# Mixture-of-experts stage in 29 tiles of 384 rows in place of 23 tiles of 512

### Which function is being tuned?

```python
def _L1_ffn_ref(x, Wg, W1, W2):          # D_MODEL 128, D_FF 512, 8 experts, top 2
    router_logits = jnp.einsum('bsd,de->bse', x, Wg)
    top_logits, top_idx = jax.lax.top_k(router_logits, TOP_K)
    top_w = jax.nn.softmax(top_logits, axis=-1)
    combine = jnp.sum(jax.nn.one_hot(top_idx, E, dtype=x.dtype) * top_w[..., None], axis=-2)
    xt = x.reshape(B * S, D)
    cw = combine.reshape(B * S, E)
    out = jnp.zeros_like(xt)
    for e in range(E):
        h = jax.nn.silu(xt @ W1[e]) @ W2[e]
        out = out + cw[:, e:e + 1] * h
...
t = t + _L1_ffn_ref(_ln_t(t), L1_ffn_Wg, L1_ffn_W1, L1_ffn_W2)
```

### What does the change do?

The expert stage's tile has a size of its own, `ET` = 384 rows (`EG` = 3 groups of 128), where it had used `CH` = 512. `TILES` becomes 29 and a region `CAP` = 11 x 384 = 4,224 rows; the blanks, the list of steps (11 for an expert in place of 8), the row loads, all tiles of the stage, its banks, and the number of scatters for a tile follow.

```diff
 NE = 8
-CAP = TOK
-TILES = (2 * TOK + NE * (CH - 1)) // CH
-SPARE = TILES - 2 * TOK // CH
+ET = 3 * P
+EG = ET // P
+STEPS_PER = -(-TOK // ET)
+CAP = STEPS_PER * ET
+TILES = (2 * TOK + NE * (ET - 1)) // ET
+SPARE = TILES + 2 * TOK // -ET
...
 def blank_expert(eng, x_slots, blank, e):
-    first, n = (e * CAP, CAP // CH) if e < NE else (NE * CAP, SPARE)
-    dst = x_slots[first:first + n * CH].rearrange("(k p j) f -> p k (j f)", p=P, j=G)
-    rows = blank[:, :, :].rearrange("p j f -> p (j f)").unsqueeze(1).broadcast_to([P, n, G * ROW])
+    first, n = (e * CAP, STEPS_PER) if e < NE else (NE * CAP, SPARE)
+    dst = x_slots[first:first + n * ET].rearrange("(k p j) f -> p k (j f)", p=P, j=EG)
+    rows = blank[:, :, :].rearrange("p j f -> p (j f)").unsqueeze(1).broadcast_to([P, n, EG * ROW])
     return eng.dma_start(dst, rows)
...
-    past = sb("past", [NE, NE], BF16, ctx)
+    past = sb("past", [NE, STEPS_PER], BF16, ctx)
...
-    z_h, z_l = k_stack[:, 0, 0:2], k_stack[:, 0, 2:4]
-    hid_h, hid_l = k_stack[:, 0, 4:8], k_stack[:, 1, 0:4]
+    z_h, z_l = k_stack[:, 0, 0:2, 0:ET], k_stack[:, 0, 2:4, 0:ET]
+    hid_h, hid_l = k_stack[:, 0, 4:8, 0:ET], k_stack[:, 1, 0:4, 0:ET]
...
-    ps_h, ps_z, ps_y, ps_t = bank[0:4], bank[4], bank[5:7], bank[7]
+    ps_h, ps_z, ps_y, ps_t = ([b[:, 0:ET] for b in banks] for banks in (bank[0:4], bank[4:5], bank[5:7], bank[7:8]))
+    ps_z, ps_t = ps_z[0], ps_t[0]
...
-            src = x_slots[bass.ds(at, CH)].rearrange("(p j) f -> p (j f)", p=P)
+            src = x_slots[bass.ds(at, ET)].rearrange("(p j) f -> p (j f)", p=P)
...
         for t in range(NB):
             pool.wait_ge(y_ready, t + 1)
-            for j in range(G):
+            for j in range(EG):
...
         def turn_z(t):
             pe.wait_ge(rows_in[t % XR], 16 * (t // XR + 1))
             need(pe, z_ready, t)
-            for j in range(G):
+            for j in range(EG):
...
         def turn_y(t):
             pe.wait_ge(y_kept, t + 1)
             need(pe, y_ready, t)
-            for j in range(G):
+            for j in range(EG):
```

More of the change, by code:

```diff
@@ L91, in conv_attention @@
         e_high = sb("e_high", [P, 2, CH], F32R, ctx)
-        count8 = sb("count8", [P, 4, NE], I32, ctx)
+        count8 = sb("count8", [P, 2, NE], I32, ctx)
+        step_no = sb("step_no", [NE, STEPS_PER], I32, ctx)
         tile_no = sb("tile_no", [NE, TILES], I32, ctx)
@@ L239, in _ @@
             pool.wait_ge(blank_steps, 1)
-            pool.iota(blank[:, :, ID_AT:ID_AT + 1].bitcast(I32), [[0, G], [1, 1]], base=2 * TOK, channel_multiplier=0
+            pool.iota(blank[:, :, ID_AT:ID_AT + 1].bitcast(I32), [[0, EG], [1, 1]], base=2 * TOK, channel_multiplier=0
                       ).then_inc(blank_steps, 1)
@@ L265, in _ @@
             pool.iota(count8[:, 1, :], [[CAP, NE]], base=0, channel_multiplier=0).then_inc(const_steps, 1)
-            pool.iota(count8[:, 2, :], [[CH, NE]], base=0, channel_multiplier=0).then_inc(const_steps, 1)
+            pool.iota(step_no[:, :], [[ET, STEPS_PER]], base=0, channel_multiplier=0).then_inc(const_steps, 1)
             pool.iota(tile_no[:, :], [[1, TILES]], base=0, channel_multiplier=0).then_inc(const_steps, 1)
-            pool.iota(tile_rows[:, :], [[CH, TILES]], base=0, channel_multiplier=0).then_inc(const_steps, 1)
+            pool.iota(tile_rows[:, :], [[ET, TILES]], base=0, channel_multiplier=0).then_inc(const_steps, 1)
             pool.iota(row_no[:, :], [[0, 1]], base=0, channel_multiplier=1).then_inc(const_steps, 1)
@@ L279, in _ @@
             pool.tensor_copy(consts["first_row"][:, :], count8[:, 1, :]).then_inc(const_steps, 1)
-            pool.tensor_copy(consts["steps_of"][:, :], count8[0:NE, 2, :]).then_inc(const_steps, 1)
+            pool.tensor_copy(consts["steps_of"][:, :], step_no[:, :]).then_inc(const_steps, 1)
             pool.tensor_copy(consts["tile_no"][:, :], tile_no[:, :]).then_inc(const_steps, 1)
@@ L1558, in _ @@
         dve.wait_ge(list_steps, 1)
-        with nc.allow_low_precision(reason="counts of at most eight"):
+        with nc.allow_low_precision(reason="counts of at most eleven"):
             nc.vector.tensor_reduce(n_tiles[:, :], past[:, :], AX.X, ALU.add).then_inc(list_steps, 1)
         dve.wait_ge(list_steps, 2)
-        nc.vector.tensor_scalar(consts["list_cols"][:, 1:2], n_tiles[:, :], -float(CH), float(CAP), ALU.mult, ALU.add
+        nc.vector.tensor_scalar(consts["list_cols"][:, 1:2], n_tiles[:, :], -float(ET), float(CAP), ALU.mult, ALU.add
                                 ).then_inc(list_steps, 1)
@@ L1875, in experts @@
     NB = TILES
-    last_row = NE * CAP + (SPARE - 1) * CH
+    last_row = NE * CAP + (SPARE - 1) * ET
     w_up = pad_h[:, 0:2 * WR * CH].rearrange("p (r n f) -> p r n f", r=WR, n=2)
     w_down = q_stack[:, :].rearrange("p b h f -> p (b h) f").rearrange("p (r n) f -> p r n f", r=WR)
-    x_rows = f32(pad_l[:, 0:XR * G * ROW]).rearrange("p (r j f) -> p r j f", r=XR, j=G)
-    z_h, z_l = k_stack[:, 0, 0:2], k_stack[:, 0, 2:4]
-    hid_h, hid_l = k_stack[:, 0, 4:8], k_stack[:, 1, 0:4]
+    x_rows = f32(pad_l[:, 0:XR * EG * ROW]).rearrange("p (r j f) -> p r j f", r=XR, j=EG)
+    z_h, z_l = k_stack[:, 0, 0:2, 0:ET], k_stack[:, 0, 2:4, 0:ET]
+    hid_h, hid_l = k_stack[:, 0, 4:8, 0:ET], k_stack[:, 1, 0:4, 0:ET]
     spare = virt[:, :].rearrange("p n h w -> p (n h w)").rearrange("p (n f) -> p n f", n=NCH)
-    hid, y_t = spare[:, 0:FB], spare[:, FB:FB + 2]
-    y_rows = spare[:, FB + 2:FB + 4].rearrange("p r (j f) -> p r j f", j=G)
+    hid, y_t = spare[:, 0:FB, 0:ET], spare[:, FB:FB + 2, 0:ET]
+    y_rows = spare[:, FB + 2:FB + 4, 0:ET].rearrange("p r (j f) -> p r j f", j=EG)
     y_homes = (f32(k_stack[:, 0]).rearrange("p a f -> p (a f)"), f32(pad_h[:, 0:TOK]))
@@ L1922, in load_rows @@
             if t >= XR:
-                sp.wait_ge(y_placed[t % 2], 16 * G * ((t - XR) // 2 + 1))
+                sp.wait_ge(y_placed[t % 2], 16 * EG * ((t - XR) // 2 + 1))
             at = entry(1, t, last_row)
-            src = x_slots[bass.ds(at, CH)].rearrange("(p j) f -> p (j f)", p=P)
+            src = x_slots[bass.ds(at, ET)].rearrange("(p j) f -> p (j f)", p=P)
             sp.dma_start(x_rows[:, t % XR].rearrange("p j f -> p (j f)"), src).then_inc(rows_in[t % XR], 16)
@@ L1960, in _ @@
                 load_rows(t + AHEAD)
-        sp.wait_ge(y_placed[0], 16 * G * ((NB + 1) // 2))
-        sp.wait_ge(y_placed[1], 16 * G * (NB // 2))
+        sp.wait_ge(y_placed[0], 16 * EG * ((NB + 1) // 2))
+        sp.wait_ge(y_placed[1], 16 * EG * (NB // 2))
         both = y_slots[:, :].rearrange("(p n j k) f -> p n (j k f)", p=P, n=NCH, k=2)
@@ L1986, in z_split @@
             need(act, hidden, FB * (t - 1))
-            nc.scalar.activation(z_h[:, t % 2], ps_z[:, :], ACT.Copy).then_inc(z_high, 1)
+            nc.scalar.activation(z_h[:, t % 2], ps_z, ACT.Copy).then_inc(z_high, 1)
         def silu(t, f):
@@ L1991, in silu @@
             need(act, hid_ready, FB * (t - 1) + f + 1)
-            nc.scalar.activation(hid[:, f], ps_h[f][:, :], ACT.Silu).then_inc(silu_done, 1)
+            nc.scalar.activation(hid[:, f], ps_h[f], ACT.Silu).then_inc(silu_done, 1)
         def high(t, f):
@@ L2012, in z_rest @@
             dve.wait_ge(z_high, t + 1)
-            nc.vector.tensor_tensor(z_l[:, t % 2], ps_z[:, :], f32(z_h[:, t % 2]), ALU.subtract
+            nc.vector.tensor_tensor(z_l[:, t % 2], ps_z, f32(z_h[:, t % 2]), ALU.subtract
                                     ).then_inc(z_ready, 1)
@@ L2023, in keep_y @@
             need(dve, y_turned, t - 1)
-            nc.vector.tensor_copy(y_t[:, t % 2], ps_y[t % 2][:, :]).then_inc(y_kept, 1)
+            nc.vector.tensor_copy(y_t[:, t % 2], ps_y[t % 2]).then_inc(y_kept, 1)
         def weigh(t):
             dve.wait_ge(y_turned, t + 1)
-            need(dve, y_placed[t % 2], 16 * G * (t // 2))
-            share = x_rows[:, t % XR, :, W_AT:W_AT + 1].broadcast_to([P, G, P])
-            nc.vector.tensor_tensor(y_rows[:, t % 2], ps_t[:, :].rearrange("p (j f) -> p j f", j=G), share, ALU.mult
+            need(dve, y_placed[t % 2], 16 * EG * (t // 2))
+            share = x_rows[:, t % XR, :, W_AT:W_AT + 1].broadcast_to([P, EG, P])
+            nc.vector.tensor_tensor(y_rows[:, t % 2], ps_t.rearrange("p (j f) -> p j f", j=EG), share, ALU.mult
                                     ).then_inc(y_ready, 1)
@@ L2079, in up @@
             need(pe, silu_done, FB * (t - 1) + f + 1)
-            split_product(pe, ps_h[f][:, :], pieces(w_up[:, t % WR, 0], f), pieces(w_up[:, t % WR, 1], f),
+            split_product(pe, ps_h[f], pieces(w_up[:, t % WR, 0], f), pieces(w_up[:, t % WR, 1], f),
                           z_h[:, t % 2], z_l[:, t % 2], True, True).then_inc(hidden, 1)
@@ L2087, in down @@
             pe.wait_ge(hid_ready, FB * t + f + 1)
-            split_product(pe, ps_y[t % 2][:, :], pieces(w_down[:, t % WR, 0], f), pieces(w_down[:, t % WR, 1], f),
```

(7 more changed lines are left out.)

### Where does the old version spend its time?

The page is one execution under the profiler, slowest core; times in us unless marked ns, Lnnn a source line. Parts: engine busy times, 40 slices in busy tenths (PEclk is TensorE's granted clock), DMA queues, the critical chain, the costliest instruction groups (busy, mean ns, idle before and its releaser), DMA issues. The chain is left out here.

```text
span 668.9 us, 10706 instructions
## 1 busy us (share of the span) xinstructions
PE 565.4 (85%) x3180; PEld 438.6 (66%) x3180; DVE 474.3 (71%) x1227; ACT 333.6 (50%) x718; POOL 262.1 (39%) x328
## 2 busy tenths in 40 slices
PE   5999999939878999999999997884199999999910
PEld 4788888727655776767676765553078888888800
DVE  6796775756467778888888797876357676776716
ACT  3321412124446555565646464552178888888700
POOL 3245344539100010141413232357504666666660
PEclk9999999968969999999999997987579999999975
DMA  8994144649731403142323223001397777786009
GB/s 268 355 371 143 65 159 161 193 159 391 212 110 48 143 16 127 33 132 59 126 65 106 87 87 105 18 32 41 96 340 241 227 242 239 238 248 212 36 9 367
DMA packets 55224, 105.46 MB, mean 158 GB/s; under 512 B 8744, under 2 KB 21689, under 8 KB 55040
## 3 DMA queue, kind: packets, MB, share of 16 engines
q1 hardware_dynamic: 49040, 94.93, 43.0%
q0 software_dynamic: 4992, 8.54, 3.6%
q10 hardware_dynamic: 1136, 1.31, 0.8%
HBM read 58.15 MB, written 48.42 MB: 159 GB/s over the span
## 5 line engine op out<-in xcount | busy, mean ns | idle before, releaser
L1978 POOL DMA_INDIRECT y_slots<-virt,pad_l x92 | 95.9, 1043 | 73.2 <-DVE virt L2030 50.1
L1304 DVE TENSOR_REDUCE s_max<-bank 128x2 f32<-128x512 f32 x128 | 85.9, 687 | 24.3 <-PE bank L1627 23.6
L1069 ACT ACTIVATE s_expd<-bank 128x512 f32<-128x512 f32 x128 | 76.9, 602 | 48.8 <-PE bank L1648 47.8
L983 POOL DMA_INDIRECT x_slots<-rows,slot_of x64 | 62.4, 976 | 67.4 <-DVE rows L1435 49.8
L2018 DVE TENSOR_TENSOR k_stack<-virt,k_stack 128x512 fp32r<-128x512 f32 x92 | 63.5, 690 | 25.5 <-ACT k_stack L1997 24.8
L947 POOL TENSOR_TENSOR ln_rstd<-ln_var,power 128x4 f32<-128x4 f32 x17 | 17.4, 1026 | 146.7 <-DVE ln_var L1280 146.6
L1663 PE MATMUL bank<-s_expd,rvx 128*64 128x256 f32 x512 | 71.7, 402 | 1.6 <-ACT s_expd L1069 1.1
L61 PE MATMUL bank<-pad_h,u_h 128*128 128x512 f32 x144 | 59.4, 412 | 9.4 <-DVE pad_l L399 8.2
L1648 PE MATMUL bank<-q_stack,k_stack 100*128 100x256 f32 x256 | 61.8, 324 | 5.2 <-DVE q_stack L1322 5.0
L1997 ACT ACTIVATE k_stack<-virt 128x512 fp32r<-128x512 f32 x92 | 58.2, 633 | 10.5 <-PE bank L63 8.0
L1992 ACT ACTIVATE virt<-bank 128x512 f32<-128x512 f32 x92 | 55.1, 598 | 14.5 <-PE bank L63 14.3
(11 more groups left out here) (260 smaller groups left out, 1321.2 us busy)
## 6 DMA issues: line engine op xcount, KB each, us to landing
x_slots<-blank SPq DMA_DIRECT2D x8, 2112.0 KB, 17.3
pad_h<-w_split SPq DMA_DIRECT2D x23, 512.0 KB, 4.1
q_stack<-w_split SPq DMA_DIRECT2D x23, 512.0 KB, 5.8
qk_rows<-qk SPq DMA_DIRECT2D x15, 512.0 KB, 3.1
k_stack<-qk_rows SPq DMA_DIRECT2D x96, 64.0 KB, 2.5
pad_l<-x_slots SPq DMA_DIRECT2D x23, 264.0 KB, 5.1
q_stack<-qk_rows SPq DMA_DIRECT2D x42, 128.0 KB, 2.5
e_raw<-in_w SPq DMA_DIRECT2D x16, 256.0 KB, 2.9
```

The costliest lines, as they stand in the source:

```text
L983: pool.indirect_dma_start(out=x_slots[:, :], out_offset=bass.IndirectOffsetOnAxis(ap=slot_of[:, ring, k, j:j + 1], axis=0), in_=rows[:, ri ...
L1069: nc.scalar.activation(expd[:, s % 4].rearrange("p a i -> p (a i)"), ps_st[s % 2][:, :], ACT.Exp).then_inc(exp_done, 1)
L1304: nc.vector.tensor_reduce(s_max[:, :, s], banks[s % len(banks)][:, :].rearrange("p (a j) -> p a j", a=2), AX.X, ALU.max).then_inc(max_done, 1)
L1978: pool.indirect_dma_start(out=y_slots[:, :], out_offset=bass.IndirectOffsetOnAxis(ap=ids, axis=0), in_=y_rows[:, t % 2, j, :], in_offset=N ...
```

### How long did it take before?

| what | value |
|---|---|
| median of 3 runs | 670.31 us (669.68 to 671.67) |
| the profiled execution, its own time | 670.67 us |
| its span in the profile | 668.9 us |
| PE / DVE / ACT / POOL busy, share of the span | 85% / 71% / 50% / 39% |
| granted TensorE clock, mean | 0.924 |
| ACT 128x512 Silu / copy (L1992 / L1997), mean | 598 / 633 ns |
| ACT 128x256 (L1076), mean | 382 ns |
| loads of weights, two per tile, 512 KB each | 4.1 and 5.8 us to landing |
| load of rows, one per tile, 264 KB | 5.1 us to landing |

### What was expected?

The prediction took TensorE's stream in the expert stage as the bound. Savings of 4.4, 1.5 and 3.9 us sum to 9.8 us, less 1.5 us for DMA traffic and blanks, giving 662.0 us, range 656.5 to 668.5 us.

### What happened to the run time?

Run time went down by 1.4%.

The changed kernel takes 660.07 us (median of four runs, 657.97 to 665.72) against 670.48 us for the kernel before beside it: a ratio of 0.9861, 95% interval 0.9831 to 0.989, 10.4 us less. One of its four runs took 665.72 us; no trace of that one was kept, and its cause is open. A second measurement of both gave 660.05 against 669.88 us, ratio 0.9857 (0.9841 to 0.9874). The forecast was 662.0 us, in a range of 656.5 to 668.5.

What follows compares the result with a forecast made beforehand.

Steps and rivals of the forecast that it cites:

- TensorE sets the pace: Expert stage, steady part: TensorE's stream, busy all of a 20 us stretch, sets the period; a tile falls from 6.44 to 4.92 us.
- a little for each product: Expert-stage products: a few nanoseconds added for each, taking a tile from 4.83 us, were all proportional, to 4.92 us.
- The steady part: First products to hand-over to the last scatters: about 22.3 periods become 28.3, 143.6 - 139.2 = 4.4 us saved.
- the fill: Expert stage's first tile: smaller pieces fill the pipeline (twelve products at half clock, the split of its rows), some 1.5 us saved.
- The end: GpSimd's serial scatters of the last three tiles, 1.29 us each: twelve become nine, 3.9 us saved.
- What was set against it: Expert stage: 1.5 us lost, as weights at 295 GB/s bring DMA share near 0.9, transfers land later, blanks grow 3%.
- The other side: Expert stage: DMA engines or ScalarE set the pace, 5.4 us a tile, kernel near 675.5 us; slower by over 0.3%: 0.08.

### Why was the prediction right?

**TensorE sets the pace.** I forecast that a tile of 384 rows takes 4.92 us, three quarters of the 6.44 us of a tile of 512 and a little for each product. The trace has 4.86 us: the stream is almost proportional to the rows, and TensorE is busy for all of a 20 us stretch at the full granted clock, before and after. That the stream shrinks with the rows is the main cause of the gain: 29 tiles of 384 are 11,136 rows, 23 of 512 are 11,776, so the stream itself shrinks from 23 x 6.44 = 148.1 to 29 x 4.86 = 140.9 us, 7.2 of the 10.4 us measured. The counter-run is 31 tiles of 384, as many rows as before within 128. The kernel takes 671.36 against 669.88 us, and nothing of the gain is left. The smaller tiles' own gain, mainly fewer scatters at the end, is in that run too. It was used up by a stream that is 2.6 us longer and, in its one trace, by 1.9 us in which TensorE waited on account of scatters that landed late.

**The steady part and the fill.** Forecast were 4.4 us for the steady part (28.3 tile periods in place of 22.3) and 1.5 us for the smaller first pieces, 5.9 together. From the landing of the placed rows to the weighing of the third last tile the traces show 5.8 us less. That the two sums agree so closely is in part luck. A tile was 0.06 us cheaper than forecast, which over 28.3 periods is 1.7 us more to gain, and about as much was lost at the start. Ahead of the first product 0.8 us was saved and not 1.5; the first twelve products were counted twice, since the 22.3 periods already hold them. And from the first product to the fourth set of row transposes it was 12.1 us before (488.45 to 500.53) and 10.2 us after (488.77 to 498.93), where three quarters would be 9.1: after its twelve first products, 0.32 us each, TensorE stood still for 0.5 us, while before the last two of the twelve already took 0.23 us in place of 0.43.

**The end.** I forecast that GpSimd, issuing the scatters of the last three tiles one after another at 1.29 us, saves 3.9 us with nine in place of twelve. From the third last weighing to the end of the last issue the traces show 4.3 us less. With only the fourth scatter of each of these tiles left out, the kernel before fell from 669.88 to 666.76 us, 3.1 us (1.7 to 3.6), and the same stretch by 3.8 us in its trace. The 7.2 us of the stream count the last tiles too, whose products run beside the waiting scatters and no longer set the time. So 5.8 and 4.3 us are another division of the same gain, not an addition to the 7.2.

**What was set against it.** I took off 1.5 us for DMA traffic that comes near the engines' limit. This term was mis-sized; it is 0 within what can be measured. Transfers did land later, as forecast (the median for a load of up weights rose from 4.1 to 5.7 us), but TensorE did not wait for them. With half the weight bytes the DMA share fell from 0.9 to 0.63 and the median stayed at 660.10 against 660.05 us. The sum without the term, 9.8 us, is what the second measurement gave (669.88 - 660.05 = 9.8), with the luck told above. The forecast also counted scatter bytes for every row. But both traces move 8.54 MB in the software queue, with 92 scatters of results before and 87 after. Of these bytes, 64 scatters of 128 placed rows of 528 bytes are 4.3 MB, and the 4.2 MB left are 8,192 rows of 512 bytes: by this sum blank rows cost an issue and move nothing.

**The other side.** The strongest way to be slower was that DMA or ScalarE, not TensorE, sets the pace. At 384 rows it did not come about, but the danger was real and came from a link that I hadn't named. Two buffers of weighed rows alternate, and a buffer is free only when its scatters have landed. With 384 rows a round of two tiles is a landing of 5.5 us and 4.2 us of weighing and issue, 9.7 us, from one scatter wait to the next (589.57 to 599.28 us), and TensorE needs 2 x 4.86 = 9.7 us for the same two tiles. The kernel stands on the edge: in the trace with 31 tiles, four rounds of 10.3 us and then a landing of 6.85 us stopped TensorE for 1.6 us. With tiles of 256 rows the edge is passed: there are 10% fewer rows, yet the kernel takes 685.33 us, because a round takes 9.05 us and the matmuls of two tiles about 6.6. With 256 rows and half the weight bytes scatters land in 4.2 in place of 6.4 us and the kernel takes 655.39 us. That ties the loss to DMA traffic, by way of the landing time. A third buffer was not tried.

### What carries over to other kernels?

Where the engine that sets the pace also works through the padding of tiles, count the padded rows. A smaller tile pays as long as that engine's time is proportional to the rows and nothing else comes to set the pace, and the count of rows times its price gives the larger part of the gain. Each smaller tile still reads its weights in full, so traffic per time rises; before the next step down, look at every ring of buffers that a transfer must free. The number of buffers times the period of a tile must cover the landing and the hand-over, with the landing time at the new traffic. An engine at the end that issues one transfer after another is a term of its own: count its issues behind the last tiles.

### What did the runs show of the hardware?

The time for an indirect scatter of 128 rows to land depends strongly on the other traffic. In the chains it was 3.5 to 4.9 us, mostly about 4.2, at a DMA share near 0.77 (256 rows, half the weight bytes), and mostly 5.5 to 7.4 us near 0.9 (384 and 256 rows, all bytes). The chains pick the landings that were waited for; the median that the profile gives for the changed kernel, from 500 to 620 us, is 5.1 us. After the last scatter, when the engines are nearly idle and the rows are blank, it was 2.12 us:

```profile
y_slots<-virt,pad_l POOLq DMA_INDIRECT x72, 5.1
```

```profile
639.10 2.12 DMA y_slots<-virt,pad_l
480.17 2.28 DMA x_slots<-rows,slot_of
```

The second line is the last scatter ahead of the stage, of 128 rows that are not blank, at a DMA share of 0.22. It took 2.28 us, so most of the difference is traffic and not the bytes of the rows.

The Trainium skill's page "DMA: Bandwidth & Descriptors", section "Anatomy of one DMA — SWDGE (gpsimd) path", gives a fixed cost of about 2.0 us and a term by bytes. The 2.12 us agree with the fixed cost. The 5.1 us in the median, and up to 7.4, for 64 KB do not follow from that sum, and the measurement decides: in these kernels a landing under load takes over twice as long in the median, and up to three times.

The three operations of ScalarE on 128x256 (Silu, copy of its result, copy of the turned rows) took 375, 418 and 379 ns, those of 128x384 took 492, 526 and 485, and those of 128x512 took 598, 633 and 592. By a straight line through the sizes about 150 to 205 ns of each don't shrink with the columns. TensorE's products, at 0.12 us for 256 columns and 0.233 us for 512, have almost none. So ScalarE's share rises as tiles shrink: it is busy for 16.4, 17.4 and 18.7 of 20 us with 512, 384 and (with half the weight bytes) 256 rows.
